# Cross attention on 8 cores: second half of the key projection moved to the end of the step, with maxima, prologue and tail reordered

**Profile.** One profiled execution on the slowest core, in us unless ns is written; L12 is line 12 of the kernel. 1 busy time (PEld: TensorE's weight loads), 2 busy tenths in 40 slices (PEclk: granted clock), 3 DMA queues, 4 the chain that ended last, 5 costly groups with the idle time before them and its releaser, 6 DMA issues. The chain is left out here.

```text
span 480.5 us, 11949 instructions; the slowest of 8 cores (477.3 to 480.5 us)
## 1 busy us (share of the span) xinstructions
PE 455.7 (95%) x4738; PEld 389.8 (81%) x4738; DVE 329.9 (69%) x501; ACT 332.0 (69%) x485; POOL 327.7 (68%) x356
## 2 busy tenths in 40 slices
PE   7899999999989999999999999999999999999997
PEld 6799998877778878788877788887888788786886
DVE  2797878976768676676777676766767676766244
ACT  3588887765766777676776767676767767676772
POOL 4357889474978667775969985875769484854651
PEclk8999999999999999999999999999999999999999
DMA  7945003400000000000000000000000000000000
GB/s 181 191 95 85 1 1 85 104 3 1 1 1 1 1 2 1 2 2 1 1 1 1 1 1 3 1 1 1 1 1 1 1 2 1 2 2 1 1 1 23
DMA packets 15794, 9.80 MB, mean 20 GB/s; under 512 B 11260, under 2 KB 14460, under 8 KB 15740
## 3 DMA queue, kind: packets, MB, share of 16 engines
q1 hardware_dynamic: 15308, 8.90, 9.0%
q10 hardware_dynamic: 432, 0.14, 0.2%
HBM read 8.77 MB, written 0.26 MB: 19 GB/s over the span
## 5 line engine op out<-in xcount | busy, mean ns | idle before, releaser
L1264 DVE TENSOR_REDUCE mx<-psS 128x2 f32<-128x804 f32 x125 | 124.4, 995 | 83.2 <-PE psS L567 83.2
L1777 POOL TENSOR_TENSOR XL<-XF,XH 124x1024 fp32r<-124x1024 f32 x64 | 152.7, 2398 | 38.3 <-ACT XH L1095 36.7
L1094 ACT ACTIVATE XF<-psA 124x1024 f32<-124x1024 f32 (+1 forms) x56 | 54.1, 966 | 36.1 <-PE psA L623 36.0
L1094 ACT ACTIVATE XF<-psB 124x1024 f32<-124x1024 f32 (+1 forms) x56 | 54.1, 966 | 35.9 <-PE psB L623 35.9
L693 PE MATMUL psO<-XH,cvH 64*97 64x512 f32 x208 | 67.4, 397 | 0.7 <-DVE osb L1322 0.7
L693 PE MATMUL psM<-XH,cvH 60*97 60x512 f32 (+1 forms) x208 | 67.5, 398 | 0.0
L693 PE MATMUL psM<-XL,cvH 60*97 60x512 f32 (+1 forms) x208 | 66.2, 391 | 0.0
L693 PE MATMUL psO<-XL,cvH 64*97 64x512 f32 x208 | 66.0, 391 | 0.0
L693 PE MATMUL psM<-XH,cvL 60*96 60x512 f32 (+1 forms) x208 | 65.9, 390 | 0.0
L693 PE MATMUL psO<-XH,cvL 64*96 64x512 f32 x208 | 65.9, 390 | 0.0
L1310 DVE TENSOR_TENSOR XL<-XF,XH 124x1024 fp32r<-124x1024 f32 (+1 forms) x48 | 53.6, 1119 | 8.3 <-ACT XH L1095 8.3
(11 more groups left out here) (253 smaller groups left out, 1258.0 us busy)
## 6 DMA issues: line engine op xcount, KB each, us to landing
c_in<-in_ctxN SPq DMA_DIRECT2D x2, 558.0 KB
wvo<-in_wo SPq DMA_DIRECT2D x1, 512.0 KB, 10.3
raw_a<-in_wo SPq DMA_DIRECT2D x2, 256.0 KB, 7.9
raw_b<-in_wqT SPq DMA_DIRECT2D x2, 256.0 KB, 5.6
raw_b<-in_wkT SPq DMA_DIRECT2D x4, 128.0 KB, 4.4
raw_b<-in_wkT SPq DMA_DIRECT2D x8, 64.0 KB, 3.7
wqk<-in_wp SPq DMA_DIRECT2D x1, 512.0 KB, 6.5
cA_in<-in_ctxT SPq DMA_DIRECT2D x2, 200.5 KB
```

The source lines that it names most:

```text
L1094: nc.scalar.activation(group_of(XF[b], g), src, ACT.Exp).then_inc(f.exp_done, 1)
L1264: nc.vector.tensor_reduce(mx[:, :, :].rearrange("p (h t) c -> p h t c", h=2)[:, :, c % NT, c // NT], halves(max_bank(s, c))[:, :, 0:SW], A ...
L1777: nc.gpsimd.tensor_tensor(lo, full, f32(hi), ALU.subtract).then_inc(f.pp_rdy, 1)
```

**Starting point.**

| | before |
|---|---|
| time, median of 3 | 482.49 us (481.91 to 482.78) |
| profiled execution | 482.58 us |
| its span on the slowest core | 480.5 us |
| PE busy | 455.7 us (95%) |
| DVE / ACT / POOL busy | 329.9 / 332.0 / 327.7 us (69 / 69 / 68%) |
| waits of PE from 230 us on that the view of waits names | 8.6 us |

**Reference program.**

```python
def _attn(x, ctx, Wq, Wk, Wv, Wo, bo):      # 16 heads of 64; x: (16, 256, 128), ctx: (16, 1601, 96)
    q, k, v = x @ Wq, ctx @ Wk, ctx @ Wv    # each reshaped to heads
    sim = jnp.einsum('bihd,bjhd->bhij', q, k) * scale
    attn = jax.nn.softmax(sim, axis=-1)
    out = jnp.einsum('bhij,bjhd->bihd', attn, v).reshape(b, n, INNER)
    return out @ Wo + bo
...
h = _ln(x, g1, be1)
x = _attn(h, h, Wq1, Wk1, Wv1, Wo1, bo1) + x
h = _ln(x, g2, be2)
x = _attn(h, context, Wq2, Wk2, Wv2, Wo2, bo2) + x
h = _ln(x, g3, be3)
y = h @ Wp + bp
a, gate = (y[..., :FF_HID], y[..., FF_HID:])
x = a * jax.nn.gelu(gate, approximate=False) @ W2 + b2 + x
```

**Patch.** In a cross step, the second part of the keys is projected two steps ahead (as the first part is) behind the side products, instead of one step ahead behind the scores of group 2. Three maxima change places: V0, S4 and the early K1 give way to S2 (behind the scores of group 2), K1 (behind the values of group 0) and V1 (behind those of group 1); V3 goes behind the whole of the values of group 3. VectorE and ScalarE follow that order, and VectorE's subtractions for groups 2 and 5 move. On GpSimd a start of a sum and the splitting of the second context's keys move. In the prologue a projection goes ahead of dummy matmuls, which drop from 6 to 2; in the tail there are 2 dummy matmuls instead of 4, and the output products of the first element go ahead of the hidden ones of the second. The amount of real work is the same.

```diff
@@ -246,7 +246,7 @@
         assert len(f2.groups[-1]) == 1 and SC == 4 and SW == JW
 
         ff = FeedForward(sem)
-        maxima_at = {"V5": 0, "S1": 1, "K1": 2, "V0": 3, "S4": 4, "V2": 5, "S5": 6, "V3": 7}
+        maxima_at = {"V5": 0, "S1": 1, "S2": 2, "K1": 3, "V1": 4, "V2": 5, "S5": 6, "V3": 7}
         assert sorted(maxima_at.values()) == list(range(f2.C)) and f2.G == 7
         POOLED, OWN = (0, 1, 3, 4), (2, 5, 6)
 
@@ -283,12 +283,14 @@
                 ring_keys(1, 0)
             ring_scores(step, 1)
             ring_scores(step, 2)
-            ring_keys(step + 1, 1)
+            if step == 0:
+                ring_keys(1, 1)
             ring_scores(step, 3)
             ring_scores(step, 4)
             ring_scores(step, 5)
             ring_keys(step + 2, 0)
             ring_scores(step, 6)
+            ring_keys(step + 2, 1)
             if step in turned_at:
                 ring_of["turned", step] = len(ring)
                 ring.append(turned_at[step])
@@ -328,8 +330,8 @@
 
         POOL_LOW = (NP + 2, NS - 3, NS - 2, NS - 1)
 
-        WARM = (9, 5, 2, 6)
-        LATE_WARM = 4
+        WARM = (9, 5, 2, 2)
+        LATE_WARM = 2
         EARLY = 2
 
         def qbank(f, s):
@@ -859,30 +861,33 @@
                 score_tiles(f, s, 2)
                 if s == 0:
                     maxima("S1")
-                if more:
-                    project_k(f, s + 1, 1)
+                    project_k(f, 1, 1)
+                    maxima("S2")
+                    values(f, s, 0)
+                else:
+                    maxima("S2")
+                    values(f, s, 0)
                 maxima("K1")
-                values(f, s, 0)
-                maxima("V0")
                 score_tiles(f, s, 3)
                 if not more:
                     side_products(f, s)
                 values(f, s, 1)
+                maxima("V1")
                 score_tiles(f, s, 4)
-                maxima("S4")
                 values_high(f, s, 2)
                 maxima("V2")
                 values_low(f, s, 2)
                 score_tiles(f, s, 5)
                 maxima("S5")
-                values_high(f, s, 3)
+                values(f, s, 3)
                 maxima("V3")
-                values_low(f, s, 3)
                 if s + 2 < NS:
                     project_k(f, s + 2, 0)
                 score_tiles(f, s, 6)
                 if more:
                     side_products(f, s)
+                if s + 2 < NS:
+                    project_k(f, s + 2, 1)
                 values(f, s, 4)
                 if s in turned_at:
                     ring_free(ring_of["turned", s])
@@ -900,7 +905,7 @@
                     last = nc.tensor.transpose(bank[:, t * P:(t + 1) * P], ff_xn[:, t, :], ident[:, :])
                 last.then_inc(ff.tp_ps, 1)
 
-            def ff_hidden(b, k):
+            def ff_hidden(b, k, between=None):
 
                 if k == 0:
                     pe.wait_ge(ff.hh_rdy, b + 1)
@@ -911,6 +916,8 @@
                 for bank, c in blocks:
                     mm(bank, wp_r[0][:, c], ff_hT[0][b][:, :], start=True, stop=False)
                     mm(bank, wp_r[1][:, c], ff_hT[0][b][:, :], start=False, stop=False)
+                if between is not None:
+                    ff_out_first(between)
                 pe.wait_ge(ff.hT_rdy, b + 1)
                 for bank, c in blocks:
                     mm(bank, wp_r[0][:, c], ff_hT[1][b][:, :], start=False, stop=True).then_inc(ff.y_ps, 1)
@@ -955,8 +962,8 @@
             project_q(f1, 0, 0, 0)
             keep_warm(WARM[2])
             self_max(f1, 0)
+            project_q(f1, 1, 1, 0)
             keep_warm(WARM[3])
-            project_q(f1, 1, 1, 0)
             turn_max(f1, 0)
             project_v(f1, 0, 0, 0)
 
@@ -991,15 +998,14 @@
             for k in range(1, FFB):
                 ff_hidden(0, k)
             ff_out_first(0)
+            ff_out_first(1)
             keep_warm(LATE_WARM, psM)
             ff_transpose(1, psM)
-            ff_out_first(1)
-            ff_hidden(1, 0)
+            ff_out_first(2)
+            ff_hidden(1, 0, between=3)
             ff_hidden(1, 1)
-            ff_out_first(2)
             ff_hidden(1, 2)
             ff_hidden(1, 3)
-            ff_out_first(3)
             for k, t in ((0, 0), (1, 0), (0, 1), (1, 1), (2, 0), (2, 1), (3, 0), (3, 1)):
                 ff_out_last(k, t)
 
@@ -1154,8 +1160,8 @@
                 if s == PREPF + 3:
                     ff_turned_high(0)
                 exps(f, s, 2)
-                if more:
-                    key_high(f, s + 1, 1)
+                if s == 0:
+                    key_high(f, 1, 1)
                 exps(f, s, 3)
                 if not more:
                     cross_divided(f, s - 1)
@@ -1168,6 +1174,7 @@
                     cross_divided(f, s - 1)
                 if s + 2 < NS:
                     q_high(f, s + 2, slot(f, s + 2))
+                    key_high(f, s + 2, 1)
                 if s == 2:
                     prepare(f, 1, 1, turn_bank(s))
                 elif s in turned_at:
@@ -1471,10 +1478,10 @@
                     prepare_xn(f, 1)
                 if s == PREPF + 1:
                     ff_norm(0)
-                if more:
-                    key_low(f, s + 1, 1)
+                cross_low(f, s, 2)
+                if s == 0:
+                    key_low(f, 1, 1)
                 maxima(3)
-                cross_low(f, s, 2)
                 if s == 0:
                     prepare_stats(f, 1)
                     prepare_moments(f, 1)
@@ -1485,15 +1492,16 @@
                 maxima(4, 5, 6, 7)
                 if more:
                     join_max(f, s + 1)
-                cross_low(f, s, 5)
                 if more:
                     max_rows(f, s + 1)
                 if s + 2 < NS:
                     key_low(f, s + 2, 0)
                 if more and s >= 1:
                     denominators(f, s - 1)
+                cross_low(f, s, 5)
                 cross_low(f, s, 6)
                 if s + 2 < NS:
+                    key_low(f, s + 2, 1)
                     q_low(f, s + 2, slot(f, s + 2))
 
             def last_product(f):
@@ -1532,6 +1540,7 @@
                     nc.vector.bn_aggr(ff_mv[:, t, :], ff_stats[:, t, :]).then_inc(ff.st_rdy, 1)
                 dve.wait_ge(ff.st_rdy, 2 + 2 * NT)
                 nc.vector.tensor_scalar(ff_ve[:, :], ff_mv[:, :, 1], EPS, None, ALU.add).then_inc(ff.ve_rdy, 1)
+                ff_product(0, 1)
                 dve.wait_ge(ff.rstd_rdy, 2)
                 for t in range(NT):
                     nc.vector.tensor_scalar(ff_xn[:, t, :], xacc[1][:, t, :], ff_mv[:, t, 0:1], ff_rstd[:, t:t + 1],
@@ -1628,14 +1637,13 @@
                 cross_step(f2, s)
             last_product(f2)
             ff_norm_last()
-            ff_product(0, 1)
             ff_product(0, 2)
+            ff_product(0, 3)
             ff_turned(1)
-            ff_product(0, 3)
-            for k in range(FFB):
+            ff_product(1, 0)
+            ff_add(0)
+            for k in range(1, FFB):
                 ff_product(1, k)
-                if k == 1:
-                    ff_add(0)
             ff_add(1)
 
         @block.gpsimd
@@ -1792,8 +1800,6 @@
                     norm_factor(f, 1)
                 if s == PREP2 + 1:
                     stage_q(f2, 0)
-                if s == PREP2 + 2:
-                    start_sum(f2, 0, 0)
                 if p == TURNED and b + 1 < NB:
                     start_sum(f, b + 1, 1 - par)
                 if s in POOL_LOW:
@@ -1802,6 +1808,8 @@
                     add_product(f, s - 2, e, (s - 2) // NP % 2)
                 if s == PREP2:
                     norm_factor(f2, 0)
+                if s == PREP2 + 2:
+                    start_sum(f2, 0, 0)
                 if s == TURNED + 1:
                     pool.wait_ge(f.add_done, s + 3)
                     unit_rows()
@@ -1846,6 +1854,8 @@
 
                 if s >= 2:
                     add_products(f, s - 2)
+                if s == PREPC:
+                    split_keys(f, 1, 0)
                 cross_low(f, s, 0)
                 cross_low(f, s, 1)
                 if s == PREPC:
@@ -1854,6 +1864,8 @@
                     stage_k(f, s + 2)
                     stage_q(f, s + 2)
                 cross_low(f, s, 3)
+                if s == PREPC:
+                    split_keys(f, 1, 2)
                 cross_low(f, s, 4)
                 if s == 0:
                     norm_factor(f, 1)
@@ -1864,10 +1876,7 @@
                     ff_turned_low(0)
                 if s < PREPC:
                     split_values(f, 1, s + 1)
-                if s == PREPC - 1:
-                    split_keys(f, 1, 0)
                 if s == PREPC:
-                    split_keys(f, 1, 2)
                     split_keys(f, 1, 3)
                 if s == PREPC + 1:
                     ff_split_weights(0)
```

**After the run.** Change in run time: +0.62%.

The changed kernel takes 485.51 us (484.84 to 486.21, 4 runs) against 482.37 us before (481.91 to 482.78, 4 runs): the ratio is 1.0062, with a 95% interval from 1.0049 to 1.0076. It is slower by 3.1 us, where 478.8 us had been forecast. Some executions are several per cent longer, with a lower granted clock on the cores of one die (one of four in the last experiment, at 529.01 us), and the times and ratios here are of the others.

A forecast was written before the change was run, and what follows sets the result against it. TensorE, busy 95% of the span, was taken to bound the cross steps, so only holes and refills could be gained. Sum: 482.5 - 4 (steps) - 1.7 (tail and prologue) + 2 (GpSimd), about 478.8 us, between 474.8 and 482.6 us.

The forecast's parts named there:

- the term for GpSimd: GpSimd splits all the second context's keys in one step instead of two: 2 us of late XL, once.
- The gain of the plain steps: Cross steps: holes removed less new waits, net about 0.3 us a step, 4 us over 14 steps.
- The two holes ahead of late maxima: Cross steps, score chunks waiting for maxima V2 and V3: 0.5 us each, both go, 1.0 us a step gained.
- The key move: Second keys projected two steps ahead in cross steps: ends one wait, adds others, net cost about 0.65 us a step.
- two new waits: Cross steps: moved keys wait for the first keys' low part, turned maxima stand closer behind V3; 0.2 us together.
- 0.5 us at the keys: Cross steps: second keys' 0.30 us wait for ACT's exponential goes, with its refill about 0.5 us gained.
- the join hole: Values of group 0 wait until psO and psM are joined: 0.7 us plus 0.25 us refill, about 0.95 us a step.
- The tail: Last product on DVE starts some 1.2 us sooner, with an earlier sum and two output products out of the way.
- The prologue: Start of the kernel, before the cross steps: a gain of perhaps 0.5 us.
- The other side: Join hole and late GpSimd cost 1.5 us a step, not 1.15, V2 and V3 gains partly covered: 485 us; slower 0.15.

The follow-up runs named there:

- the last experiment: Kernel before the change, with only the second part of the keys of step 8 projected earlier, behind the side products of step 6: 488.12 us, ratio 1.0124.

**Why the prediction was wrong.**

**The main cause.** The change makes the second part of the keys of step 8, the first step of the second batch element, due one step earlier, in step 6. It needs the second element's context, which GpSimd finishes splitting only at the end of that step. TensorE (PE) waits 3.3 us, and its granted clock stands at half (0.50, which is 1.2 GHz) for some 3 to 6 us of the work behind the wait, depending on the core. That piece of the program grows from 22.81 to 26.90 us. With this one projection back in its old place, and GpSimd's splits too, the kernel took 479.51 us, 6.0 us less; with the splits alone put back it took 485.14 us, so they are not what helped. With this one projection moved in the kernel before it took 488.12 us, 6.0 us more by the ratio of 1.0124. The slowdown of 3.1 us is these 6 us less the 2.9 us that the rest of the change gains (479.51 us against 482.37 us).

**The step that failed** was the term for GpSimd. The prediction said that all splits now fall in one step and cost "2 us of late XL there, once". Where 2 us were put, the two pieces ahead of the batch change grew by 5.6 us. The prediction never asked whether the moved projection's own input was there in time. The trace before had the answer: on its slowest core the fourth split ends at 270.79 us, in a step whose maxima are joined at 264.42 us, and PE comes to the projection's new place about 2 us after that join (in the changed kernel, core 2, at 267.4 us for a join at 265.37 us). That would have been some 4 us before the split's end. The timeline of the kernel before, core 5:

```profile
265.54 1.34 POOL L1646 CAST cAH<-cA_in 128x200 fp32r<-128x200 f32 x1
...
270.17 0.62 POOL L1719 TENSOR_TENSOR cEL<-cE_in,cEH 128x200 fp32r<-128x200 f32 x1
```

The order on GpSimd was not at fault; a consumer had been moved ahead of its producer. XL was late by 1.5 us, near the 2 us of the forecast, but not for the reason given: with the splits back where they had been it was late by the same 1.5 us, and only with the key move undone in all steps did the wait shrink to 0.2 us. That the size was near is luck. How the key move delays XL stays open.

**The clock** was not in the sum at all. With 14 dummy matmuls that kept TensorE busy through the same wait the kernel took 482.60 us, with a granted clock of 1.0 in that stretch: 2.9 us of the 6 us are the clock's by the device time (2.1 us by the mean over the cores of the profiled executions), and the 3.1 us that are left are about the wait itself. The Trainium skill, page "TensorE: Matmul & The Clock Gate", section "What's actually happening", says that the gate has two states, half and full rate, and sets them by how busy the engine has been. The trace agrees: on core 2 it is 0.50 in the windows behind the wait, and 1.00 in those ahead of it and from 277 us on.

**The gain of the plain steps** was mis-sized, and this is the other large part of the miss. It was put at 0.3 us in each of 14 steps, 4 us; the twelve steps away from start and batch change gave 1.3 us in all. Eight of them went from 21.85 to 21.61 us, 0.24 us less; the other four got longer, by 0.1 to 0.3 us (join 14 to 15 on core 5: 22.69 us against 22.42 us), and what lengthens those was not run. That the eight came near 0.3 us is in part luck, as two errors cancel. The two holes ahead of late maxima were to give 1.0 us a step; with the new places of the maxima, but the keys where they had been, a plain step took 21.56 us, so they gave 0.29 us. The key move was to cost about 0.65 us a step, 0.95 us for the join and 0.2 us for two new waits less 0.5 us at the keys; it cost 0.05 us, although the join hole itself came as forecast (15 waits, 0.7 us each).

**Step 0** was not looked at: it grew by 1.18 us, of which 0.5 us is only the later place of the join. In it PE waits once for a maximum of DVE for 1.30 us, where no wait for a maximum was longer than 0.2 us before. Timeline of the changed kernel, core 2:

```profile
125.72 0.45 PE L569 MATMUL psS<-K2H,qH 64*128 64x402 f32 x2 [1.30 <-DVE mx L1271]
```

DVE now takes its subtraction of group 2 (2.40 us there) and then the low half of the keys ahead of that maximum. With the key move undone the same wait is 0.42 us and step 0 takes 20.19 us, so most of this is of that move too, in DVE's order.

**The tail** was right in its mechanism: the last product starts 1.31 us earlier after `ff_h` (4.20 us against 5.51), for a forecast of 1.2 us. The piece from the last join to the end gives 2.41 us, 0.5 us of it because the join stands later in its step. The prologue, put at 0.5 us, shows 0.28 us in this pair of executions; over all profiled ones it takes 110.34 to 111.13 us in the six kernels that have the change there and 111.35 and 111.41 us in the two that have not, 0.7 us less on average. Neither tail nor prologue was put back alone.

**The other side** that the prediction had named, 485 us from a join hole and a late GpSimd that cost 1.5 us in every step, is close to the measured time, but by luck: the plain steps got shorter, and the loss was made once.

**What was a false trail:** the largest sum in the view of waits, 10.3 us for the join, is nearly free on balance. With the key move undone in all steps, and this wait gone, a plain step is only 0.05 us shorter (21.56 us), as a wait of 0.30 us for ScalarE and one of 0.24 us for a maximum take its place.

**What to carry to other kernels.**

When an operation is moved to an earlier round of a loop, look at the round in which its input changes (a new batch element, a new tile): list the producers of that input, with their end in the trace, and the time at which the consumer will now stand. A steady step says nothing of this; here one of fourteen moves cost 6 us. The other thirteen did not pay either: with all fourteen undone the kernel took 477.61 us, 1.9 us less than with that one alone undone (by the mean span of the cores, 473.04 against 475.88 us). And price a wait of TensorE of some microseconds with the clock that follows it: here 3.3 us of waiting brought 2.9 us more.

**What the runs showed of the hardware that was not expected.**

- Behind a single wait of 3.3 us (2.9 us on the profiled core of the run with one projection moved) the granted clock stood at 0.50, in a kernel whose PE is busy 93% of the span. On five cores of the changed kernel it fell during the wait and was full again 5 to 6 us after work resumed. On cores 3, 4 and 6, with the same wait, it fell 0.7 to 1.2 us after work had resumed (core 3: work from 270.32 us, half from 271.4 us, full from 274.8 us), and the stretch was 0.7 to 1.2 us shorter than on the others. Dummy work of the length of the wait kept it at 1.0 and gave back 2.9 us.
- A float32 matmul of 128 by 128 with 128 columns, issued in a row, takes 0.234 us, as two entries in the profile (48 entries for 24 matmuls, 5.62 us).
- DVE's subtraction for XL got slower on the same shapes: 1374 ns on average against 1119 ns, and DVE's busy time rose from 329.9 to 342.7 us. A cast of GpSimd that takes 0.29 us elsewhere takes 1.29 us beside it. In the timelines of the changed kernel, core 2, the two overlap:

```profile
326.75 1.78 DVE L1317 TENSOR_TENSOR XL<-XF,XH 124x1024 fp32r<-124x1024 f32 x1 [0.41 <-ACT XH L1101]
```

```profile
327.38 1.29 POOL L1654 CAST wkH<-w2raw 128x128 fp32r<-128x128 f32 x1
```

The subtraction starts while GpSimd's own XL (from 325.06 us, 2.39 us long) still runs, and the cast ends at 328.67 us, just behind the subtraction's end at 328.53 us: each seems to wait for the other to finish. The Trainium skill, page "SBUF — State Buffer", section "SBUF: two separate sides", says just this: a pair of ports is shared by the two engines as an exclusive lock, which a VectorE instruction with two SBUF inputs takes against a GpSimd one that reads SBUF, and the loser is blocked for the whole instruction. The trace agrees in these ends; no run here isolates it, and it lies on no path that set the time of a plain step. The last split of the second context has such a cast as well (1.34 us for `cEH` against 0.35), which makes up about 1 us of the wait of 3.3 us by my estimate (1.34 less 0.35).
